# A convolution, attention and expert layer on eight cores: waits, copies and transfers placed anew

## The chip, the cores and the metric

One Trainium2 chip, eight of its cores. Each core computes one image of the batch and no core talks to another. The metric is the device time of the slowest core in microseconds (us). The program runs once per launch.

Of a core's engines TensorE (PE) multiplies matrices from SBUF into PSUM, VectorE (DVE) and ScalarE (ACT) read and write both memories, GpSimd (POOL) reads and writes SBUF, and SyncE (SP) issues transfers. Each engine runs its own instruction list in order; semaphores connect them.

## The reference

An image is 128 channels by 16 x 16 pixels. Three residual blocks follow each other:

```python
x = x + conv_attention(group_norm(x, 32 groups))
#   channel norm with gain g; q, k, v = depthwise3x3(conv1x1(.))
#   q = softmax over the 16 channels of a head * scale
#   k = softmax over the 256 pixels
#   ctx = k v^T per head;  out = conv1x1(silu(q ctx), w_out)
t = tokens(x)                       # 256 tokens of 128 channels
t = t + local_attention(layernorm(t))
#   8 heads; 16 window tokens attend over their chunks (softmax),
#   240 feature tokens attend over 17 neighbours (softmax) and
#   one window output (softmax over a chunk); output projection
t = t + experts(layernorm(t))
#   8 experts, hidden 512, exact gelu; top 2 by softmax of a gate;
#   sum over experts of weight * (gelu(t W1 + b1) W2 + b2)
```

Everything is float32. The eight experts are all computed for all tokens; the weights of those not chosen are zero.

## The kernel before, in words

The kernel holds channels on the 128 partitions and the 256 pixels in the free dimension, so most instructions work on 128 x 256. There is no loop over tiles: the network is unrolled once, and the lists of the five engines are written out by hand. What sets the order is the place of an instruction in its engine's list and the semaphore it waits for.

The front computes group means and variances with 1-column matmuls (L406, L407, L411), turns wq1 and wk1 with the identity (L409, L412), scales the centering matrix (L692) and applies it (L416), takes a variance (L419) and makes q, k, v by three products (L422 to L424). The depthwise convolutions of q and v are 18 matmuls each with diagonal matrices (L432, drawn by GpSimd at L817); that of k runs on VectorE (L899 to L913). Softmax of q is qmax, difference, exponential, sum, reciprocal and product (L925 to L937), with its intermediate in the SBUF tile qT.

A float32 matmul is two hardware matmuls, so a count in the profile is twice that of the code there. The experts are computed with float32r, one pass each: a value is split into a rounded high half and the low rest, and a product is three matmuls (`PASSES`). For the weights ScalarE rounds the high half (`high_weights`, L683) and GpSimd subtracts it (`low_weights`, L826): 16 halves of 128 x 512, w1 and w2 of eight experts. ScalarE makes them in gaps of its list: halves 0 to 12 before the gelus, 13 to 15 behind the last gelu of experts 2, 3 and 4 (L791). GpSimd's list is: constants, zeroed pads, diagonals, low_weights 0 to 13, the gate's small steps (L835 to L850), low_weights 14 and 15, sums into X2 (L860). The activations are split by VectorE (hs_split at L1031 and L1034, `high_tiles` and `low_tiles` for the hidden values).

TensorE's expert list is: expert 0's hidden tiles, the gate, expert 1's hidden tiles mixed with expert 0's output tiles, hidden(2), output(1), the transpose of the gate's weights (L651), then hidden(e) and output(e - 1). A hidden tile or output tile is three matmuls over 256 columns, a block of four tiles twelve. The gate weights go to DRAM and come back broadcast over partitions (L383, L386), and VectorE weighs each expert's output with them (L1061), the first one behind the first low tiles of expert 4.

SyncE's queue issues x, taps_w, attn_w, then eight experts of 514.5 KB each; ScalarE's queue issues conv_w, con (constants), and three small ones.

## Time and profile before

| what | value |
|---|---|
| median of 3 runs | 86.31 us (85.95 to 86.69) |
| profiled execution | 86.34 us |
| its span on the slowest core, core 3 | 84.6 us (cores: 82.5 to 84.6) |
| TensorE matmul / weight load busy | 64.6 us (76%) / 56.7 us (67%) |
| VectorE / ScalarE / GpSimd busy | 49.0 (58%) / 46.5 (55%) / 37.4 us (44%) |
| chain that ended last, by engine | PE 63%, ACT 11%, DVE 10%, DMA 8% |
| DMA | 6.67 MB, nearly all of it in the first 22 us |

The time is that of the whole execution as the device counts it; the span runs from the first to the last instruction of one core, so 1.7 us lie outside it. In a chain of waits each line is a piece of the span: an instruction that ran, or a transfer or a wait that the next one stood on. "PE bank L608 x12" are twelve matmuls of line 608 which follow each other. In a timeline the bracket tells how long the engine was idle before the instruction and what released it.

### The profile page before, as it was taken

Reading aid. Unit: us, or ns where it says so; the run is one execution under the profiler, and the core shown is the slowest. Engines: PE = TensorE matmul, PEld = TensorE weight load, DVE = VectorE, ACT = ScalarE, POOL = GpSimd, SP = SyncE. Lnnn points to the kernel's source line nnn. Section 1 sums busy time; section 2 is a strip of 40 time slices with the busy share of each in tenths; the row PEclk is TensorE's granted clock in tenths of the full one; section 3 lists DMA queues with packets and bytes.
Section 4 is the critical chain, followed back from the end, with each engine's and each line's share of the span. In section 5 each row is a group of like instructions: output and inputs, shape, how many; then the busy total and the mean of one; then the engine's idle time right before and its main releaser. Section 6 shows DMA issues by size and latency. Waiting matters only on the chain.

```text
span 84.6 us, 1727 instructions; the slowest of 8 cores (82.5 to 84.6 us)
## 1 busy us (share of the span) xinstructions
PE 64.6 (76%) x623; PEld 56.7 (67%) x623; DVE 49.0 (58%) x122; ACT 46.5 (55%) x109; POOL 37.4 (44%) x54
## 2 busy tenths in 40 slices
PE   0043579999998979999689579900699999999740
PEld 0043257999985756897476379900699999999630
DVE  2951024896872056847670769300764579999960
ACT  4100527891483707755994968890006999669100
POOL 4913992699965000003595500008710148876200
PEclk9999999999999999999999999997556999888888
DMA  0969999997000000000000000000000763000001
GB/s 11 192 171 268 286 306 333 325 335 286 31 8 0 0 0 0 4 8 0 4 8 0 0 0 0 8 0 0 0 0 4 114 254 128 8 4 0 0 0 62
DMA packets 2780, 6.67 MB, mean 79 GB/s; under 512 B 450, under 2 KB 979, under 8 KB 2772
## 3 DMA queue, kind: packets, MB, share of 16 engines
q1 hardware_dynamic: 2336, 6.01, 22.7%
q10 hardware_dynamic: 436, 0.56, 2.8%
q8 instruction: 5, 0.08, 0.4%
q14 instruction: 3, 0.02, 0.1%
HBM read 6.43 MB, written 0.14 MB: 78 GB/s over the span
## 4 chain that ended last, share of the span: by engine, by line
PE 63%; ACT 11%; DVE 10%; DMA 8%; issue 3%; POOL 2%; SPq 0%; DVEq 0%; ACTq 0%
PE bank L608 15%; PE bank L584 11%; PE bank L432 9%; DMA taps_w<-in_taps 8%; DVE hid_split_lo L1054 3%; DVE prod_y L1061 2%; DVE hs_split_lo L1034 2%; ACT L715 2%; POOL w_split_lo L826 1%; ACT hid L788 1%; PE bank L416 1%; PE bank L419 1%; PE bank L502 1%; PE bank L464 1%; ACT w_split_hi L683 1%
## 5 line engine op out<-in xcount | busy, mean ns | idle before, releaser
L826 POOL TENSOR_TENSOR w_split_lo<-expert,w_split_hi 128x512 fp32r<-128x512 f32 x16 | 20.6, 1303 | 34.5 <-ACT w_split_hi L683 34.4
L788 ACT ACTIVATE hid<-bank,expert 128x256 f32<-128x256 f32 x32 | 13.8, 477 | 9.8 <-PE bank L584 9.6
L608 PE MATMUL bank<-hid_split_hi,w_split_hi 128*128 128x256 f32 x32 | 10.2, 319 | 5.3 <-DVE hid_split_lo L1054 5.3
L1054 DVE TENSOR_TENSOR hid_split_lo<-hid,hid_split_hi 128x512 fp32r<-128x512 f32 (+1 forms) x19 | 12.4, 671 | 0.8 <-ACT hid_split_hi L790 0.6
L608 PEld LDWEIGHTS bank<-hid_split_hi,w_split_hi 128*128 128x128 f32 x32 | 6.9, 217 | 5.7 <-issue 5.6
L584 PE MATMUL bank<-hs_split_hi,w_split_hi 128*128 128x256 f32 x32 | 9.8, 308 | 0.8 <-DVE hs_split_hi L1031 0.8
L608 PE MATMUL bank<-hid_split_lo,w_split_hi 128*128 128x256 f32 x32 | 10.0, 314 | 0.0
L608 PE MATMUL bank<-hid_split_hi,w_split_lo 128*128 128x256 f32 x32 | 9.8, 307 | 0.0
L584 PE MATMUL bank<-hs_split_lo,w_split_hi 128*128 128x256 f32 x32 | 9.3, 301 | 0.7 <-DVE hs_split_lo L1034 0.7
L683 ACT ACTIVATE w_split_hi<-expert 128x512 fp32r<-128x512 f32 x16 | 9.5, 626 | 0.0
L584 PE MATMUL bank<-hs_split_hi,w_split_lo 128*128 128x256 f32 x32 | 9.5, 299 | 0.0
L584 PEld LDWEIGHTS bank<-hs_split_hi,w_split_hi 128*128 128x128 f32 x32 | 6.8, 214 | 1.1 <-issue 1.1
L608 PEld LDWEIGHTS bank<-hid_split_lo,w_split_hi 128*128 128x128 f32 x32 | 7.0, 219 | 0.2
L584 PEld LDWEIGHTS bank<-hs_split_lo,w_split_hi 128*128 128x128 f32 x32 | 6.6, 210 | 0.9 <-DVE hs_split_lo L1034 0.9
L608 PEld LDWEIGHTS bank<-hid_split_hi,w_split_lo 128*128 128x128 f32 x32 | 7.0, 219 | 0.0
L584 PEld LDWEIGHTS bank<-hs_split_hi,w_split_lo 128*128 128x128 f32 x32 | 6.8, 213 | 0.0
L790 ACT ACTIVATE hid_split_hi<-bank,expert 128x256 fp32r<-128x256 f32 x14 | 6.8, 483 | 0.0
L1045 DVE CAST hid_split_hi<-hid 128x512 fp32r<-128x512 f32 (+1 forms) x11 | 5.2, 475 | 2.5 <-ACT hid L788 2.5
L860 POOL TENSOR_TENSOR X<-X,prod_y 128x256 f32<-128x256 f32 x6 | 5.5, 917 | 1.6 <-DVE prod_y L1061 1.0
L432 PEld LDWEIGHTS bank<-diag,q_side 128*128 128x128 f32 x36 | 5.5, 240 | 0.2
L432 PE MATMUL bank<-diag,q_side 128*128 128x128 f32 x36 | 5.3, 320 | 0.0
L406 PE MATMUL bank<-mv,off_group 128*128 128x1 f32 x2 | 0.6, 348 | 5.0 <-DVE mv L879 5.0
(233 smaller groups left out, 137.7 us busy)
## 6 DMA issues: line engine op xcount, KB each, us to landing
expert<-in_expert SPq DMA_DIRECT2D x8, 514.5 KB, 12.2
share<-comb_rows SPq DMA_DIRECT2D x4, 256.0 KB, 5.0
con<-in_const ACTq DMA_DIRECT2D x1, 342.0 KB, 6.8
attn_w<-in_attn SPq DMA_DIRECT2D x1, 324.0 KB, 7.9
conv_w<-in_conv ACTq DMA_DIRECT2D x1, 199.0 KB, 3.4
taps_w<-in_taps SPq DMA_DIRECT2D x1, 137.0 KB, 6.4
X<-in_x SPq DMA_DIRECT2D x1, 128.0 KB, 3.2
out<-X SPq DMA_DIRECT2D x1, 128.0 KB, 1.7
```

The source lines that it names most:

```text
L432: t = mm(tile(out, half), neighbours(sides[x], x, y, half), tile(diag[m], 3 * n + y), start=(n == 0 and half == 0 and y == 0), stop=(n == ...
L584: return mm(P[f], tile(w_split[e][0][a], f), hs_split[b][:, :], start=(a, b) == PASSES[0], stop=(a, b) == PASSES[-1])
L608: t = mm(P[FT + e % Y_BANKS], tile(w_split[e][1][a], f), hid_split[e % 2][b][:, f * PIX:(f + 1) * PIX], start=(f == 0 and (a, b) == PASSES ...
L683: S(w_split[e][layer][0][:, :], raw_weight(e, layer), ACT.Copy).then_inc(w_hi, 1)
L715: nc.scalar.preload_act_table_set("silu_and_others")
L788: S(hid[e % 2][:, pixel], P[f], ACT.Gelu, bias=b1(e, f)).then_inc(gelu_done, 1)
L790: S(hid_split[e % 2][0][:, pixel], P[f], ACT.Gelu, bias=b1(e, f)).then_inc(gelu_hi, 1)
L826: G.tensor_tensor(w_split[e][layer][1][:, :], raw_weight(e, layer), w_split[e][layer][0][:, :].bitcast(F32), ALU.subtract).then_inc(w_read ...
L860: G.tensor_tensor(X2[:, :], X2[:, :], prod_y[e % Y_BANKS][:, :], ALU.add).then_inc(added, 1)
L1034: V.tensor_tensor(hs_split[1][:, :], hs[:, :], hs_split[0][:, :].bitcast(F32), ALU.subtract).then_inc(hs_lo, 1)
L1045: V.tensor_copy(hid_split[e % 2][0][:, part], hid[e % 2][:, part]).then_inc(hid_hi, 1)
L1054: V.tensor_tensor(low, hid[e % 2][:, part], high.bitcast(F32), ALU.subtract).then_inc(hid_lo, 1)
```

## The change

Queues: SyncE issues x, conv_w, experts 0 and 1, attn_w, con, then experts 2 to 7; ScalarE issues taps_w and the three small ones.

TensorE: `keep_clock` issues float32r matmuls over a zeroed tile `idle` into bank 7 and uses none of the results: 16 at the start, 2 behind the group means, 4 behind the variance (which moves ahead of the transposes of the weights), 3 behind the centering. One of four `local_bias` matmuls stays ahead of silu's product. In attention the transposes of pw and their copy come first, X1's centering moves behind the local scores, and vw's products move behind those that give the window output.

PSUM: the q softmax, the local softmax, and the feature tokens' window softmax stay in their PSUM banks until the division writes them to SBUF; qT is gone. hs is scaled in PSUM (P[6], new semaphore hs_scaled), its low half taken from there, and then copied to hs.

Weights: ScalarE makes halves 0 and 1 around the first side copies, 2 to 8 before the exponential of q, 9 behind that of k, 10 to 12 around silu, 13 and 14 in attention and 15 after the last variance. None is left among the gelus. GpSimd waits for aqs_ready ahead of low_weights 11 to 15 and has all 16 ahead of the gate's steps. It also computes off_group and center now, and zeroes the pads only once xs is ready. The silu table is loaded after the copy of vT; parbias is computed after context.

The diff, without the declarations of idle, the two new semaphores and qT's removal, and with shortened context:

```diff
--- before
+++ after
@@ -147,6 +147,7 @@
 eps = sb("eps", C, 1)
+idle = sb("idle", C, PIX, dtype=F32R)
 parbias = sb("parbias", C, 2)
@@ -373,9 +375,11 @@
     sp.dma_start(X[:, :], x_d).then_inc(x_in, 16)
-    sp.dma_start(taps_w[:, :], taps_d).then_inc(taps_in, 16)
-    sp.dma_start(attn_w[:, :], attn_d).then_inc(attn_in, 16)
+    sp.dma_start(conv_w[:, :], conv_d).then_inc(conv_in, 16)
     for e in range(NE):
+        if e == 2:
+            sp.dma_start(attn_w[:, :], attn_d).then_inc(attn_in, 16)
+            sp.dma_start(con[:, :], const_d).then_inc(const_in, 16)
         sp.dma_start(expert[e][:, :], expert_d[e]).then_inc(expert_in[e], 16)
@@ -401,19 +405,29 @@
+    def keep_clock(i, count):
+        for _ in range(count):
+            mm(P[i], idle[:, 0:C], idle[:, :], start=True, stop=True)
+    pe.wait_ge(idle_set, 1)
+    keep_clock(7, 16)
     pe.wait_ge(off_made, 1)
 ...
     mm(bank[1][:, 0:1], group, mv[:, 0:1], start=True, stop=True).then_inc(gmean_ready, 1)
+    keep_clock(7, 2)
+    pe.wait_ge(gspread_done, 1)
+    mm(bank[2][:, 0:1], group, gspread[:, :], start=True, stop=True).then_inc(gvar_ready, 1)
+    keep_clock(7, 4)
     pe.wait_ge(taps_in, 16)
     transpose(bank[3][:, 0:C], taps_w[:, 0:C], ident)
-    pe.wait_ge(gspread_done, 1)
-    mm(bank[2][:, 0:1], group, gspread[:, :], start=True, stop=True).then_inc(gvar_ready, 1)
     transpose(bank[3][:, C:2 * C], taps_w[:, TAP_COLS:TAP_COLS + C], ident).then_inc(turned_w, 1)
 ...
     mm(P[4], scaled_center[:, :], xs[:, :], start=True, stop=True).then_inc(centered, 1)
+    keep_clock(7, 3)
     pe.wait_ge(filled, 4)
@@ -470,11 +485,12 @@
     mm(P[0], ident, const("bandmask"), start=True, stop=True)
-    for g in range(NG):
-        local_bias(g)
+    local_bias(0)
     pe.wait_ge(silu_ready, 1)
 ...
     mm(P[7], conv_out_wt, silu[:, :], start=True, stop=True).then_inc(conv_done, 1)
+    local_bias(1)
+    local_bias(2)
@@ -486,9 +502,8 @@
-    pe.wait_ge(ak_raw_ready, 1)
-    mm(P[6], center, X1[:, :], start=True, stop=False)
+    local_bias(3)
@@ -514,25 +529,27 @@
     pe.wait_ge(hn_ready, 1)
+    pe.wait_ge(pw_exp, 1)
+    turn(bank[3], pw, TILES).then_inc(pwT_ready, 1)
+    shift_scores(0)
     for k in range(TILES):
 ...
     t.then_inc(v_proj, 1)
-    shift_scores(0)
-    pe.wait_ge(pw_exp, 1)
-    turn(bank[3], pw, TILES).then_inc(pwT_ready, 1)
     shift_scores(1)
-    pe.wait_ge(hwin_ready, 2)
-    for g in range(NG):
-        t = mm(bank[4][:, g * C:(g + 1) * C], tile(hwin, g), av_w, start=False, stop=True, skip_group_check=True)
-    t.then_inc(vw_proj, 1)
+    pe.wait_ge(ak_raw_ready, 1)
+    mm(P[6], center, X1[:, :], start=True, stop=False)
+    pe.wait_ge(aq_ready, 1)
+    mm(bank[5][:, 0:FEA], ident, const("wmask")[:, NW:], start=True, stop=False)
 ...
     t.then_inc(ow_ready, 1)
-    pe.wait_ge(aq_ready, 1)
-    mm(bank[5][:, 0:FEA], ident, const("wmask")[:, NW:], start=True, stop=False)
+    pe.wait_ge(hwin_ready, 2)
+    for g in range(NG):
+        t = mm(bank[4][:, g * C:(g + 1) * C], tile(hwin, g), av_w, start=False, stop=True, skip_group_check=True)
+    t.then_inc(vw_proj, 1)
     pe.wait_ge(aqs_ready, 1)
@@ -661,9 +678,8 @@
     S = nc.scalar.activation
-    act.dma_start(conv_w[:, :], conv_d).then_inc(conv_in, 16)
+    act.dma_start(taps_w[:, :], taps_d).then_inc(taps_in, 16)
     nc.scalar.preload_act_table_set("natural_log_exp_and_others")
-    act.dma_start(con[:, :], const_d).then_inc(const_in, 16)
     act.dma_start(key_valid[:, :], rows_d).then_inc(rows_in, 16)
@@ -702,24 +718,27 @@
+    high_weights(0, 1)
     side_copies(q_side, q_side_ready)
-    high_weights(0, 1)
+    high_weights(1, 2)
     side_copies(v_side, v_side_ready)
-    high_weights(1, 7)
+    high_weights(2, 9)
     act.wait_ge(qd_ready, 1)
-    S(qT[:, :], qT[:, :], ACT.Exp).then_inc(eq_ready, 1)
+    S(P[0], P[0], ACT.Exp).then_inc(eq_ready, 1)
     act.wait_ge(kmax_ready, 1)
     S(ek[:, :], k[:, :], ACT.Exp, bias=negkmax[:, :], accum_out=ksum[:, :]).then_inc(ek_ready, 1)
+    high_weights(9, 10)
     act.wait_ge(ekT_ready, 1)
     S(ekT[:, :], P[4], ACT.Copy).then_inc(ekT_copied, 1)
-    nc.scalar.preload_act_table_set("silu_and_others")
     act.wait_ge(vT_ready, 1)
     S(vT[:, :], P[2], ACT.Copy).then_inc(vT_copied, 1)
-    high_weights(7, 8)
+    nc.scalar.preload_act_table_set("silu_and_others")
+    high_weights(10, 11)
 ...
     nc.scalar.preload_act_table_set("natural_log_exp_and_others")
+    high_weights(11, 13)
@@ -739,42 +758,40 @@
         act.wait_ge(sl_shifted, half + 1)
-        S(local_weights(half), local_scores(half), ACT.Exp).then_inc(pl_exp, 1)
+        S(local_scores(half), local_scores(half), ACT.Exp).then_inc(pl_exp, 1)
 ...
+    act.wait_ge(pwT_ready, 1)
+    S(pwT[:, :], P[3], ACT.Copy).then_inc(pwT_copied, 1)
     local_exp(0)
 ...
     S(avn[:, :], P[7], ACT.Copy).then_inc(avn_ready, 1)
-    act.wait_ge(pwT_ready, 1)
-    S(pwT[:, :], P[3], ACT.Copy).then_inc(pwT_copied, 1)
     local_exp(1)
 ...
     S(vw[:, :], bank[4][:, :], ACT.Copy).then_inc(vw_ready, 1)
-    high_weights(8, 9)
+    high_weights(13, 14)
     act.wait_ge(pw_rec, 1)
 ...
     copy_local(0, P[2])
-    high_weights(9, 10)
     act.wait_ge(ws_bias, 1)
-    S(wn[:, NW:], bank[5][:, 0:FEA], ACT.Exp, bias=wbias[:, :], scale=prec[:, :], accum_out=wsum[:, :]).then_inc(ws_exp, 1)
+    S(bank[5][:, 0:FEA], bank[5][:, 0:FEA], ACT.Exp, bias=wbias[:, :], scale=prec[:, :], accum_out=wsum[:, :]).then_inc(ws_exp, 1)
     copy_local(1, P[4])
-    high_weights(10, 11)
+    high_weights(14, 15)
 ...
             S(to, pv, ACT.Copy, scale=parity[:, h2:h2 + 1]).then_inc(ready, 1)
-    high_weights(11, 12)
 ...
     rsqrt(2, rstd3, P[4])
-    high_weights(12, 13)
+    high_weights(15, 16)
@@ -788,8 +805,6 @@
                 S(hid_split[e % 2][0][:, pixel], P[f], ACT.Gelu, bias=b1(e, f)).then_inc(gelu_hi, 1)
-            if e in (2, 3, 4) and f == FT - 1:
-                high_weights(2 * NE - 5 + e, 2 * NE - 4 + e)
             if (e, f) == (1, 1):
@@ -807,9 +822,13 @@
                     pattern=[[GSIZE, GROUPS], [0, GSIZE]], compare_op=ALU.is_ge, fill=0.0, base=GSIZE - 1, channel_multiplier=-1).then_inc(group_made, 1)
+    pool.wait_ge(ident_made, 1)
+    pool.wait_ge(group_made, 1)
+    G.tensor_tensor(off_group, ident, group, ALU.subtract).then_inc(off_made, 1)
+    G.tensor_scalar(center, ident, 1.0 / C, None, ALU.subtract).then_inc(center_made, 1)
+    pool.wait_ge(xs_ready, 1)
     for t in (*q_side, kpad, *v_side):
         G.memset(t[:, :], 0.0).then_inc(pads_zeroed, 1)
-    pool.wait_ge(ident_made, 1)
     for m, taps in ((0, q_taps), (1, v_taps)):
@@ -829,7 +848,9 @@
     G.tensor_copy(wn[:, 0:NW], const("pick")).then_inc(pick_ready, 1)
-    low_weights(2, 2 * NE - 2)
+    low_weights(2, 11)
+    pool.wait_ge(aqs_ready, 1)
+    low_weights(11, 2 * NE)
@@ -849,8 +870,6 @@
-    low_weights(2 * NE - 2, 2 * NE)
@@ -867,10 +886,7 @@
     V.memset(mean, 1.0 / C).then_inc(filled, 1)
-    dve.wait_ge(ident_made, 1)
-    V.tensor_scalar(center, ident, 1.0 / C, None, ALU.subtract).then_inc(center_made, 1)
-    dve.wait_ge(group_made, 1)
-    V.tensor_tensor(off_group, ident, group, ALU.subtract).then_inc(off_made, 1)
+    V.memset(idle[:, :].bitcast(F32), 0.0).then_inc(idle_set, 1)
@@ -926,24 +942,24 @@
     dve.wait_ge(qmax_ready, 1)
-    V.tensor_tensor(heads(qT[:, :]), heads(P[0]), per_head(qmax), ALU.subtract).then_inc(qd_ready, 1)
+    V.tensor_tensor(heads(P[0]), heads(P[0]), per_head(qmax), ALU.subtract).then_inc(qd_ready, 1)
     dve.wait_ge(fold_made, 1)
 ...
     dve.wait_ge(eq_ready, 1)
-    V.tensor_reduce(qsum[:, :], heads(qT[:, :]), AX.X, ALU.add).then_inc(q_norm, 1)
+    V.tensor_reduce(qsum[:, :], heads(P[0]), AX.X, ALU.add).then_inc(q_norm, 1)
     dve.wait_ge(q_norm, 1)
 ...
     dve.wait_ge(q_norm, 2)
-    V.tensor_tensor(heads(qn[:, :]), heads(qT[:, :]), per_head(qrec), ALU.mult).then_inc(qn_ready, 1)
+    V.tensor_tensor(heads(qn[:, :]), heads(P[0]), per_head(qrec), ALU.mult).then_inc(qn_ready, 1)
     dve.wait_ge(ek_ready, 1)
     V.reciprocal(krec[:, :], ksum[:, :]).then_inc(krec_ready, 1)
-    dve.wait_ge(const_in, 16)
-    V.tensor_scalar(parbias[:, :], const("parscale"), col("bq"), None, ALU.mult).then_inc(parbias_ready, 1)
     dve.wait_ge(qc_ready, 1)
     V.tensor_copy(qc[:, :], P[5]).then_inc(qc_copied, 1)
+    dve.wait_ge(const_in, 16)
     dve.wait_ge(krec_ready, 1)
 ...
     V.scalar_tensor_tensor(context[:, :], bank[6][:, 0:C], krec[:, :], const("ctxmask"), ALU.mult, ALU.mult).then_inc(ctx_masked, 1)
+    V.tensor_scalar(parbias[:, :], const("parscale"), col("bq"), None, ALU.mult).then_inc(parbias_ready, 1)
@@ -977,7 +993,7 @@
         dve.wait_ge(pl_exp, half + 1)
-        V.tensor_reduce(lsum[:, first:last], local_weights(half), AX.X, ALU.add).then_inc(pl_sum, 1)
+        V.tensor_reduce(lsum[:, first:last], local_scores(half), AX.X, ALU.add).then_inc(pl_sum, 1)
@@ -986,7 +1002,7 @@
         dve.wait_ge(pl_rec, half + 1)
-        V.tensor_tensor(local_weights(half), local_weights(half), per_query(lrec, half), ALU.mult).then_inc(pl_ready, 1)
+        V.tensor_tensor(local_weights(half), local_scores(half), per_query(lrec, half), ALU.mult).then_inc(pl_ready, 1)
@@ -1015,7 +1031,7 @@
     dve.wait_ge(ws_rec, 1)
-    V.tensor_scalar(wn[:, NW:], wn[:, NW:], wrec[:, :], None, ALU.mult).then_inc(mix_ready, 1)
+    V.tensor_scalar(wn[:, NW:], bank[5][:, 0:FEA], wrec[:, :], None, ALU.mult).then_inc(mix_ready, 1)
@@ -1029,9 +1045,11 @@
     V.tensor_tensor(hs_split[0][:, :], P[6], rstd3[:, :], ALU.mult).then_inc(hs_hi, 1)
-    V.tensor_tensor(hs[:, :], P[6], rstd3[:, :], ALU.mult).then_inc(hs_ready, 1)
-    dve.wait_ge(hs_ready, 1)
-    V.tensor_tensor(hs_split[1][:, :], hs[:, :], hs_split[0][:, :].bitcast(F32), ALU.subtract).then_inc(hs_lo, 1)
+    V.tensor_tensor(P[6], P[6], rstd3[:, :], ALU.mult).then_inc(hs_scaled, 1)
+    dve.wait_ge(hs_hi, 1)
+    dve.wait_ge(hs_scaled, 1)
+    V.tensor_tensor(hs_split[1][:, :], P[6], hs_split[0][:, :].bitcast(F32), ALU.subtract).then_inc(hs_lo, 1)
+    V.tensor_copy(hs[:, :], P[6]).then_inc(hs_ready, 1)
```

## Rows read from the trace of the kernel before

**Rows 1.** Chain of waits of core 3, the front: start us, us, what.
```profile
1.23 6.44 DMA taps_w<-in_taps
...
9.58 1.21 PE bank L416 x2
...
14.23 0.85 PE bank L424 x2
15.09 5.13 PE bank L432 x36
...
20.66 2.68 PE bank L432 x24
...
24.00 1.28 ACT L715
```
**Rows 2.** Timeline of core 3: start us, us, engine, line, operation, out<-in, [idle before].
```profile
5.68 0.22 DVE L882 SCALAR_TENSOR_TENSOR gspread<-bank,mv 128x1 f32<-128x1 f32 x1 [0.83 <-PE bank L406]
```
**Rows 3.** Chain of waits of core 3, the middle.
```profile
28.14 1.08 PE bank L464 x8
...
31.53 0.43 PE bank L482 x2
```
**Rows 4.** Timeline of core 3, attention and the way to the experts.
```profile
39.52 1.29 POOL L826 TENSOR_TENSOR w_split_lo<-expert,w_split_hi 128x512 fp32r<-128x512 f32 x1 [11.99 <-ACT w_split_hi L683]
39.63 1.43 DVE L989 TENSOR_TENSOR sl<-sl,lrec 128x224 f32<-128x224 f32 x1
...
47.33 0.41 DVE L1032 TENSOR_TENSOR hs<-bank,rstd 128x256 f32<-128x256 f32 x1
47.49 1.28 ACT L780 ACT_TABLE_LOAD   x1
...
47.77 1.33 DVE L1034 TENSOR_TENSOR hs_split_lo<-hs,hs_split_hi 128x256 fp32r<-128x256 f32 x1
...
49.58 2.45 ACT L788 ACTIVATE hid<-bank,expert 128x256 f32<-128x256 f32 x6 [0.81 <-PE bank L584]
```
**Rows 5.** Windows of core 3: stretch, length, busy us of each engine, granted clock, DMA.
```profile
54.20:60.00 5.80, 1.02 (x10) 0.85 (x8) 0.96 (x3) 2.82 (x7) 2.38 (x6) 0.85 0.01 3
60.00:64.90 4.90, 4.90 (x23) 4.84 (x24) 2.61 (x7) 0.88 (x2) 1.30 (x4) 0.50 0.01 2
```
**Rows 6.** Timeline of core 3, around TensorE's idle stretch.
```profile
52.77 0.18 DVE L1091 TENSOR_TENSOR gate_eq<-gate_order,con 128x32 f32<-128x32 uint32 x1
...
57.17 1.26 POOL L826 TENSOR_TENSOR w_split_lo<-expert,w_split_hi 128x512 fp32r<-128x512 f32 x1 [8.34 <-ACT w_split_hi L683]
```
**Rows 7.** Chain of waits of core 3, the experts.
```profile
62.24 0.21 PE bank L651
...
65.45 1.41 PE bank L608 x12
...
74.21 1.61 PE bank L608 x12
```
**Rows 8.** The page's part 6, DMA issues: KB, median us from issue to landing.
```profile
conv_w<-in_conv ACTq DMA_DIRECT2D x1, 199.0 KB, 3.4
```
**Rows 9.** Tile expert in the window 6.0 to 6.9, core 3: expert 4's transfer.
```profile
L379 SPq DMA_DIRECT2D expert<-in_expert x1: 925/925/925, 6.0 to 6.0; - x1
...
DMA to landing us min/median/max: 12.8/12.8/12.8
```
**Rows 10.** Tile share in the window 64.0 to 64.3, core 3: the first share transfer.
```profile
L386 SPq DMA_DIRECT2D share<-comb_rows x1: 339/339/339, 64.2 to 64.2; - x1
...
DMA to landing us min/median/max: 4.2/4.2/4.2
```
**Rows 11.** Windows of core 3, VectorE alone: length, busy us, granted clock, DMA.
```profile
69.50:79.40 9.90, 9.76 (x17) 0.85 0.10 35
```
**Rows 12.** The page's part 2, 40 slices of 2.1 us: granted TensorE clock in tenths.
```profile
PEclk9999999999999999999999999997556999888888
```
**Rows 13.** Windows of core 0, columns as in rows 5.
```profile
41.40:44.70 3.30, 3.30 (x9) 2.57 (x9) 0.12 (x1) 1.15 (x4) 1.82 (x2) 0.50 0.00 0
```

9 lines of the change are left out of this document (5 added, 4 removed).

## The prediction

> **What bounds the kernel now.** I read the chain of waits of core 3, the slowest, from its start, then the timeline beside its non-TensorE pieces, then the windows of the stretch where TensorE stands idle. The profiled execution took 86.34 us, its span 84.6; I add 1.7 to a span. The median of the runs, 86.31, is the same to 0.03, so the sum is made against either.
>
> The reader should see five places. At the front the chain stands on the transfer of taps_w until 7.67 [rows 1], although gspread, which the group variance needs, is ready at 5.90 [rows 2]: the variance matmul is queued behind the taps transpose. Then TensorE runs at its lower level: a fp32 pair over 256 columns costs 0.85, the same pair 0.43 at 31.5 [rows 1, 3]. In the middle four bias matmuls (L464, 1.08) stand ahead of the silu product [rows 3]. Before the experts VectorE takes 1.43 and 1.33 for tensor_tensors with two SBUF operands while GpSimd rounds weights, against 0.41 with a PSUM source during the same kind of GpSimd work [rows 4]. The largest: from 54.2 to 60 TensorE is busy 1.02 us [rows 5], since the gate's GpSimd steps, for which VectorE has gate_eq at 52.95, are queued behind low_weights, and that sat idle 8.34 us for a w_split_hi that ScalarE makes only after expert 2's gelus [rows 6]. After it, 23 matmuls take 4.90 at granted clock 0.50 [rows 5], 0.213 each, against 1.41 for 12, 0.117 each [rows 7].
>
> **Front.** taps_w goes first on ScalarE's queue, where conv_w now lands in 3.4 us [rows 8]; conv_w takes taps_w's place. Even at taps_w's 7.67 it would be in time: after the change its readers are the copy of first_w and VectorE's v_w scaling, wanted at about 7.8. Sixteen dummies start once idle is filled (about 1.6) and at 0.213 last to 5.0, when the group mean matmuls start today (gspread at 5.68, rows 2, is one such step later). They may hold the group mean 0 to 0.3 up; I take 0.1. The variance matmul then issues near 6.1, not after 7.67 plus a transpose, about 8.0. off_group and center move to GpSimd: by the w_split_lo row, 1.26 for 512 columns [rows 6], 128 columns cost 0.3 to 0.5 each; it is done near 3.3, X has not landed. The seven memsets now wait for xs_ready, 6.3; q diagonals follow them at about 8.5 to 10.9, needed one by one from 11.4: hidden. L416 starts at 7.7, not 9.58 [rows 1]: **1.9**.
>
> Clock: the records grant 1.00 all along here, but the durations show the lower level, and the rate rose inside the q depthwise: 36 matmuls took 5.13 where 24 take 2.68 [rows 1], so 36 would take 4.0 (1.1 less). With the array kept busy from 1.6 and every later gap filled (2, 4 and 3 dummies), I take it as raised by L416. Then L416 and L419 save 0.5 each; of the three first products (0.85 each) 1.3 goes but q_side's rstd then ends last, so 1.1. Sum **3.2**. The bounds are 0 (no earlier rise) and 3.2.
>
> The silu table load (1.28, to 25.28) leaves vT's copy, which TensorE has ready at 24.9 (20.66 + 2.68, 0.2 of transposes, 12 x 0.112): **0.4** [rows 1]. It then ends with high_weights(10, 11) about when lin_ready comes: a tie, 0 to 0.3 lost.
>
> What is late next: ScalarE now converts high_weights(2, 9) before the q exponential, and the ninth half needs expert 4, issued at 6.0 and landed 12.8 later, at 18.8 on this core [rows 9]. The bytes ahead of it are the same ones (attention weights and constants only change places with experts 0 and 1), so it lands alike; the two that moved back land near 12, and their first readers, the folded weights' products and GpSimd's pick copy, come after 15. Conversion 0.6, q exponential and ek about 1.1 more: ek at 20.4; the ek transposes and the last 12 depthwise matmuls (0.112 each, rows 1) give vT at 22. Without that wait, 25.3 - 1.9 - 3.2 - 0.4 gives 19.8. I take 21.7 (expert 4 a little earlier without the constants' queue beside it): 1.9 handed back, **front 3.6**, bounds 1.9 and 5.5.
>
> **Middle.** One bias matmul instead of four before silu's product: 3/4 of 1.08 is **0.8** [rows 3]; two fall into the wait for sq2, one into the wait for ak. high_weights(11, 13), about 1.1 after the table load of 1.28, end as the variance arrives; a tie again. L491 leaves a wait and goes to the dense attention part: +0.4, a pair [rows 3]; vw's four products now stand ahead of the window scores: 0 to +0.5. In return local_divide(1) reads PSUM and costs 0.4 instead of 1.43 [rows 4], and ScalarE has no weight half ahead of the window exponential. gout, plT, exponential and plT are then its own chain, 1.7 long instead of 2.2. Net **0**, bounds -0.6 to +0.6. The in-place PSUM softmaxes cost what the SBUF ones did (0.4 an instruction); qn is relieved but not on the path. GpSimd's new wait for aqs_ready holds low_weights(11, 16), 5 x 1.27 = 6.4; the last half is made by ScalarE before the gelu table load and so is done at about 44.3 in the new time.
>
> hs_split_lo takes 0.42 rather than 1.33, from PSUM, though hs_scaled (0.41) still precedes it; gate's hs copy comes behind, and the gate matmuls want it 2 us later. The first gelu, 49.58, could come 0.9 earlier; the gelu table load, begun at 47.49 and moved by nothing, ends at 48.77 [rows 4], so **0.8**. To here 5.2: first gelu at 44.4.
>
> **Experts.** With GpSimd free from 44.3, the gate's first GpSimd steps run when gate_eq is there, about 47.7 [rows 6]: 3.4 us of slack. VectorE's reciprocal and first low tiles of expert 1 follow at 48.4 to 49.4, and TensorE comes for them at 49.8 (1.02 busy from 54.2, less the 5.2 and the drain; rows 5); the idle stretch goes, save 0.3 for gate_comb, and so does its low clock. The gate transpose, 62.24 [rows 7], comes at 51.0: 5.2 from before, 4.8 idle less those 0.3, and 12 matmuls at 0.117 instead of 0.213, 1.2, with the transpose's own 0.1 beside it: 5.8 to 6.0. I take **6.0**.
>
> From there two chains. TensorE: 11 blocks of 12 at 1.61 [rows 7], 17.7, reach 69.0; at 1.41, 66.8. VectorE: share is issued 1.9 after the transpose and lands in 4.2 [rows 7, 10], so the first weighing can start at 57.1; today's stretch from it to the last low tile is 9.9 us with VectorE busy 9.76 [rows 11], less 0.4 for a w_split_lo no longer in its way: 66.6. After 79.4 the span has 5.2 left, 2.0 of it the last block and its start, 3.2 the weighing, the sum and the store. So VectorE's chain ends at 71.8, TensorE's slower case at 69.0 + 3.2 = 72.2, and I take 72.3. Sum: 3.6 + 0.8 + 0 + 0.8 + 6.0 + 1.1 = 12.3, and 86.34 - 12.3 = **74.0**.
>
> **A rule that speaks against it.** The last quarter of the span is granted 0.8 [rows 12], and a block then takes 1.61 rather than 1.41 [rows 7]. It came some 12 us after dense work resumed at 60; with no pause it would come sooner in the stage. The Trainium skill, TensorE: Matmul & The Clock Gate, section Seeing it yourself, says that a die with three cores in dense matmuls is held at 13/16 of its clock while the load lasts. By that rule the saved pause is partly paid with a slower clock. The trace agrees in the level, the 8s of that row. My 69.0 goes by such blocks; at 1.41 TensorE would end at 66.8 and VectorE's 71.8 would be the span, 0.5 less.
>
> **Rivals.**
> 1. *The front clock does not rise before the depthwise.* For: gaps of 0.3 us stay at the two gathers, the dummies are only 16, and in today's front much of 9.6 to 15 was busy without a rise. The 3.2 goes, of which 1.9 was hidden behind expert 4; with 0.2 for dummies in the way, +1.5: 75.5. Chance 0.17.
> 2. *The clock takes more later.* 13/16 from the first expert tile on costs 60 further matmuls x 0.017 = 1.0; and a 1.2 GHz stretch like core 0's at 41.4 to 44.7 [rows 13] costs up to 1.65 on the slowest core. +2.6: 76.6. The skill's rule above is the first half of it. Chance 0.18.
> 3. *The weights wait grows.* If expert 4 comes later with eight cores' transfers starting alike, or the three ScalarE ties are all lost, +1 to +2: 75.5. Chance 0.1.
> 4. *Slower than before.* TensorE falls to 1.2 GHz in the short gaps before the experts and stays there: 192 expert matmuls at 0.213 end at 44.4 + 40.9 = 85.3, and 3.2 and 1.7 give 90.2. It decides once 128 matmuls (12.3 / 0.096) run low. Against it: today's low stretch ended 4.9 us after work resumed [rows 5]. Chance 0.03.
> 5. *The edits do not take effect*: GpSimd is held elsewhere (aqs_ready late by over 3.3 us) and the gate's wait stays, while the front gains: 86.3 - 5.2 = 81. Chance 0.03. With the front's gains eaten too, within 1%: 0.02.
>
> **How the numbers follow.** The forecast, 74.0 (72.2 to 75.2 by its bounds), has 0.47. The range 72.0 to 77.8 takes it and rivals 1 to 3 and leaves out about 0.2: 4, 5, a front at its best bound and unpriced mishaps. One per cent, 0.9 us, is what a measurement can tell. Faster 0.95, within 1% 0.02, slower 0.03.
>
> **What would show it.** L416 near 7.7 with a first pair of 0.43 (steps one and two); ScalarE's idle time on expert 4 before the q exponential, vT's copy at 21 to 22; silu's product right behind one bias matmul; L989 and hs_split_lo at about 0.4; first gelu at 44 to 45, straight behind its table load; no TensorE pause over 0.5 us among the experts and no granted 0.50 there; share landing at 57. The prediction is wrong if TensorE still waits for low tiles at expert 1, if the front's pairs keep 0.85 to the depthwise, or if the clock drops below 0.8 within the experts.

## The result, and the profile after

The changed kernel took 80.0 us (median of four; 79.34 to 81.1), the kernel before 86.13 beside it: ratio 0.927, 95% interval 0.919 to 0.935. It is 6.1 us faster by these medians and 6.3 by the ratio, where 12.3 us were forecast, and 2.2 us above the range. In some executions, whatever the kernel, the cores of one die are granted a lower clock and the time is longer: all ratios here leave these out (81.1 is one), and a dash in place of a ratio means that too few others were left. The profiled execution took 79.34 us; its span on the slowest core, core 4, is 77.6, so 1.7 lie outside it as before.

Spans by core first, because they differ here by 6 us where they differed by 2 before:

```profile
core 0: 75.5 us, clock 0.966
core 1: 73.4 us, clock 0.985
core 2: 74.6 us, clock 0.999
core 3: 74.3 us, clock 0.977
core 4: 77.6 us, clock 0.934
core 5: 75.3 us, clock 0.977
core 6: 71.4 us, clock 0.992
core 7: 74.9 us, clock 0.977
```

The chain of waits of core 4, from the front to the experts (start us, us, what):

```profile
8.00 0.68 PE bank L429 x2
...
11.53 4.26 PE bank L446 x36
...
22.27 5.45 DVE parbias L962
28.07 0.44 DVE sq L967
28.55 1.22 PE bank L496 x2
29.77 0.85 PE bank L498 x2
...
34.95 1.75 PE bank L517 x120
...
57.85 1.40 PE bank L601 x12
```

The start of the front is near its forecast of 7.7: L429 (L416 before, at 9.58 in [rows 1]) starts at 8.00. In the experts the idle stretch of [rows 5] is gone: a block of twelve takes 1.40, and from the first expert tile to the gate's transpose TensorE is busy 8.04 of 8.60 us (last window below). In between stands one instruction of VectorE, parbias, an operation on 128 x 2 elements, with 5.45 us. After it fp32 pairs take 0.85 (L498) and more, the price they had at the lower level of the clock in [rows 1]. The page's part 2 of the same kernel, 40 slices of 1.9 us, and the windows of core 4 (stretch, length, busy us of each engine, granted clock, DMA share, GB/s) agree:

```profile
PEclk9999999999999955555899999999999999999999
```
```profile
21.90:27.60 5.70, 3.53 (x16) 2.17 (x14) 5.69 (x2) 3.86 (x6) 5.70 (x5) 0.95 0.00 0
27.60:37.20 9.60, 8.64 (x139) 6.62 (x140) 4.55 (x15) 3.20 (x8) 2.58 (x3) 0.50 0.01 3
...
48.60:57.20 8.60, 8.04 (x62) 7.58 (x62) 6.75 (x28) 7.64 (x18) 4.21 (x9) 1.00 0.01 2
```

The 5s stand where the attention runs. In the first window TensorE is busy 3.53 of 5.70 us; then its clock is granted at 0.50 for 10.2 us. Who held parbias is read from the timelines of VectorE and GpSimd, core 4:

```profile
21.91 0.35 DVE L961 SCALAR_TENSOR_TENSOR context<-bank,krec,con 128x128 f32<-128x128 f32 x1 [0.64 <-PE bank L474]
22.18 5.53 DVE L962 TENSOR_SCALAR parbias<-con,conv_w 128x2 f32<-128x2 f32 x1
27.63 0.41 DVE L965 COPY xc<-bank 128x256 f32<-128x256 f32 x1
```
```profile
6.55 0.97 POOL L831 MEMSET q_side<- 128x290 f32 x3 [2.91 <-DVE xs L900]
...
13.92 0.13 POOL L839 MEMSET sl<- 128x32 f32 x1
14.00 2.51 POOL L845 TENSOR_TENSOR w_split_lo<-expert,w_split_hi 128x512 fp32r<-128x512 f32 x2
16.45 0.20 POOL L850 COPY wn<-con 128x16 f32<-128x16 f32 x1
16.61 11.09 POOL L845 TENSOR_TENSOR w_split_lo<-expert,w_split_hi 128x512 fp32r<-128x512 f32 x9
```

The reader should see three things. xc, on which the attention waits, is queued behind parbias and starts 0.08 us before parbias' listed end. GpSimd's nine low halves run without a gap from 16.61 to 27.70, and parbias ends when they do. And that run begins at 14.00 because everything of GpSimd's list ahead of it stood 2.91 us on xs. On the eight cores parbias took 4.50, 3.53, 4.47, 0.29, 5.53, 4.48, 1.10 and 3.61 us; the six long ones all end at the end of GpSimd's run.

Core 6, where it took 1.10, shows what the forecast had described: vT's copy at 21.10 (forecast 21.7), first gelu at 43.86 (44.4), the gate's transpose at 51.14 (51.0), span 71.4 (72.3). It is the fastest core, and the forecast was for the slowest. Core 3, the other one that was not held, took 74.3: its clock was granted at 0.50 from 40.4 to 43.8. So the stall is not all that separates the cores.

```profile
22.65 1.10 DVE L962 TENSOR_SCALAR parbias<-con,conv_w 128x2 f32<-128x2 f32 x1
```

### The profile page after: what moved, and what is told of

It is laid out like the page before. It is cut to its first block, busy times and chain, and to the rows that moved or that the text cites. A ratio compares the mean times of both kernels' runs of the same rounds, so it can differ in the third digit from the quotient of the medians.

```text
span 77.6 us, 1782 instructions; the slowest of 8 cores (71.4 to 77.6 us)
## 1 busy us (share of the span) xinstructions
PE 65.7 (85%) x648; PEld 58.2 (75%) x648; DVE 48.1 (62%) x122; ACT 46.7 (60%) x109; POOL 38.5 (50%) x56
## 4 chain that ended last, share of the span: by engine, by line
PE 62%; DVE 19%; ACT 7%; POOL 4%; issue 4%; DVEq 0%; ACTq 0%
PE bank L446 11%; PE bank L625 10%; PE bank L601 9%; DVE parbias L962 7%; PE bank L411 6%; DVE hid_split_lo L1072 4%; PE bank L517 2%; DVE prod_y L1079 2%; PE bank L496 2%; PE bank L404 2%; PE bank L509 1%; PE bank L504 1%; ACT rstd L690 1%; PE bank L551 1%; DVE hid_split_hi L1063 1%
## 5 line engine op out<-in xcount | busy, mean ns | idle before, releaser
L1072 DVE TENSOR_TENSOR hid_split_lo<-hid,hid_split_hi 128x512 fp32r<-128x512 f32 (+1 forms) x19 | 12.3, 664 | 0.5 <-ACT hid_split_hi L807 0.3
L625 PE MATMUL bank<-hid_split_hi,w_split_hi 128*128 128x256 f32 x32 | 9.2, 287 | 0.7 <-DVE hid_split_lo L1072 0.7
L601 PE MATMUL bank<-hs_split_hi,w_split_hi 128*128 128x256 f32 x32 | 9.0, 285 | 0.8 <-DVE hs_split_hi L1047 0.8
L625 PE MATMUL bank<-hid_split_lo,w_split_hi 128*128 128x256 f32 x32 | 9.2, 286 | 0.0
L625 PE MATMUL bank<-hid_split_hi,w_split_lo 128*128 128x256 f32 x32 | 8.9, 279 | 0.0
L411 PE MATMUL bank<-idle 128*128 128x256 f32 x25 | 5.9, 400 | 1.7 <-DVE idle L889 1.7
L625 PEld LDWEIGHTS bank<-hid_split_hi,w_split_hi 128*128 128x128 f32 x32 | 6.0, 188 | 0.9 <-issue 0.9
L411 PEld LDWEIGHTS bank<-idle 128*128 128x128 f32 x25 | 5.1, 289 | 1.7 <-DVE idle L889 1.7
L625 PEld LDWEIGHTS bank<-hid_split_lo,w_split_hi 128*128 128x128 f32 x32 | 6.0, 188 | 0.2
L625 PEld LDWEIGHTS bank<-hid_split_hi,w_split_lo 128*128 128x128 f32 x32 | 6.0, 188 | 0.0
L962 DVE TENSOR_SCALAR parbias<-con,conv_w 128x2 f32<-128x2 f32 x1 | 5.5, 5532 | 0.0
## 6 DMA issues: line engine op xcount, KB each, us to landing
expert<-in_expert SPq DMA_DIRECT2D x8, 514.5 KB, 10.9
```

Source lines behind the costliest of these rows:

```text
L411: mm(P[i], idle[:, 0:C], idle[:, :], start=True, stop=True)
L601: return mm(P[f], tile(w_split[e][0][a], f), hs_split[b][:, :], start=(a, b) == PASSES[0], stop=(a, b) == PASSES[-1])
L625: t = mm(P[FT + e % Y_BANKS], tile(w_split[e][1][a], f), hid_split[e % 2][b][:, f * PIX:(f + 1) * PIX], start=(f == 0 and (a, b) == PASSES ...
L962: V.tensor_scalar(parbias[:, :], const("parscale"), col("bq"), None, ALU.mult).then_inc(parbias_ready, 1)
L1072: V.tensor_tensor(low, hid[e % 2][:, part], high.bitcast(F32), ALU.subtract).then_inc(hid_lo, 1)
```

## Experiments

Times are medians; "before" was 85.9 to 86.4 beside each. Each run starts from the changed kernel unless it says otherwise. The kernel of the first experiment, the changed one with parbias on GpSimd, is the base of several others and is called A. "Held" is said of a VectorE operation that lasts until GpSimd's whole run of low halves is over; "let in" of one that gets done while the run goes on.

| kernel | us | ratio to before (95%) |
|---|---|---|
| changed | 80.0 | 0.927 (0.919 to 0.935) |
| A: parbias on GpSimd | 75.70 | 0.880 (0.876 to 0.884) |
| parbias at its old place | 83.65 | two executions |
| GpSimd pauses for parbias | 79.09 | - |
| before + weights part | 78.76 | 0.916 (0.912 to 0.919) |
| A, no dummies | 75.74 | 0.881 (0.878 to 0.884) |
| A, three halves back | 82.14 | 0.954 (0.948 to 0.961) |
| A, softmaxes in SBUF | 83.94 | - |
| A, same operation into PSUM added | 76.24 | 0.886 (0.881 to 0.890) |
| A, expert 4 late | 75.19 | 0.872 (0.867 to 0.876) |
| the same + dummies in attention | 74.71 | 0.866 (0.860 to 0.871) |
| A, loads issued as before | 74.62 | 0.863 (0.858 to 0.868) |
| combined | 74.11 | 0.856 (0.852 to 0.860) |
| A, softmaxes in SBUF, no dummies | 87.46 | - |
| A, softmaxes in SBUF, loads as before | 83.19 | - |
| A, softmaxes in SBUF, GpSimd's front as before | 76.19 | one execution |
| before + weights part, parbias on GpSimd | 79.99 | one execution |
| changed, GpSimd's xs wait out | 75.12 | 0.871 (0.866 to 0.877) |

### Where parbias runs

**A, parbias made by GpSimd** behind its copy of pick, ahead of the run of low halves:
```diff
             G.tensor_copy(wn[:, 0:NW], const("pick"))...
+            G.tensor_scalar(parbias[:, :], const("parscale"), col("bq"), None, ALU.mult)...
-            V.tensor_scalar(parbias[:, :], const("parscale"), col("bq"), None, ALU.mult)...
```


> The changed kernel with one instruction moved: parbias (128 x 2) is computed by GpSimd behind its pick copy instead of by VectorE behind context. Theory S (VectorE's SBUF-to-SBUF tensor_scalar cannot start while GpSimd's unbroken run of low_weights lasts, and TensorE, waiting for xc and sq behind it, then loses its clock): VectorE copies xc at 24 to 26 on every core instead of 27.6, no granted 0.50 between 25 and 40 on the cores that had it from 27 to 37, slowest span 72 to 73, time 73.5 to 75, a gain of 5 to 6.5 us over the changed kernel's 80.0. Rival C (the clock falls by itself in the attention part, whatever VectorE does, and that is the loss): 2 to 3 us gained, time 77 to 78, granted 0.50 stays on several cores. Rival P (parbias is only where the wait shows; VectorE would wait there for another thing): no change, 80.

75.70 us, 4.3 less, where 73.5 to 75 and a gain of 5 to 6.5 were expected: xc came at 24.7 to 25.6 on seven cores and at 27.0 on the slowest, and the stretches at 0.50 from 27 and 28 us were gone. But three cores had one from 38.8 to 40.6 on, and the slowest span was 74.7, not 72 to 73. On core 4 of this kernel nothing stands between context and xc but TensorE's products:

```profile
22.66 0.35 DVE L962 SCALAR_TENSOR_TENSOR context<-bank,krec,con 128x128 f32<-128x128 f32 x1 [0.64 <-PE bank L474]
25.34 0.42 DVE L965 COPY xc<-bank 128x256 f32<-128x256 f32 x1 [2.33 <-PE bank L490]
```
From context to xc are 2.68 us, against 5.72 in the changed kernel on the same core (3.0 more). From xc to aq are 2.65 against 3.96, from aq to hs_split_lo 15.2 against 17.3: the low clock cost 3.4 more. vT had been 0.7 earlier there, so 3.0 + 3.4 - 0.7 = 5.7 of the 5.9 us between the two spans of core 4 (77.6 and 71.7). The stall is the larger part of the miss of 6.0: 4.3 us of the median, and with it out the time lies in the range. Of the other 1.7, core 5, A's slowest, shows two signs: its vT's copy came at 23.07, behind late expert weights, and it was granted 0.50 from 40.6 to 44.0.

**parbias on VectorE at its old place**, behind krec:
```diff
+            V.tensor_scalar(parbias...)      # behind krec, ahead of qc
             V.tensor_copy(qc[:, :], P[5])...
-            V.tensor_scalar(parbias...)      # behind context
```


> The changed kernel with parbias back at its old place in VectorE's list, ahead of the copy of qc. Theory S: the same instruction waits just as long or longer, since the same run of low_weights covers it (it would start at 19.5 and end near 26 to 27.7); now qc, context and silu stand behind it too, so the time is 80 to 83. Rival M (the move behind context was the mistake): the instruction takes 1.2 us or less, as in the kernel before, and the time is 74 to 75.

83.65 us (82.77 and 84.53). parbias took 0.35 to 1.27 us on seven cores, whose spans are 72.0 to 72.8, and 7.66 on core 7, whose span is 81.1. Cores 1 and 7, each with GpSimd's run:

```profile
16.14 11.10 POOL L845 TENSOR_TENSOR w_split_lo<-expert,w_split_hi 128x512 fp32r<-128x512 f32 x9
19.55 0.35 DVE L957 TENSOR_SCALAR parbias<-con,conv_w 128x2 f32<-128x2 f32 x1
...
16.61 11.05 POOL L845 TENSOR_TENSOR w_split_lo<-expert,w_split_hi 128x512 fp32r<-128x512 f32 x9
20.03 7.66 DVE L957 TENSOR_SCALAR parbias<-con,conv_w 128x2 f32<-128x2 f32 x1
27.60 0.41 DVE L959 COPY qc<-bank 128x256 f32<-128x256 f32 x1
```
One core in eight sets the time. The time is what the theory said, but its mechanism showed on one core only. Core 1 asked 3.41 us into the run and was let in after 0.35, core 7 asked 3.42 into it and was held: to within 0.01 us the moment of asking doesn't decide. The old place is not the cure.

**GpSimd pauses**: it waits for parbias behind three of the low halves.
```diff
-            low_weights(2, 11)
+            low_weights(2, 5)
+            pool.wait_ge(parbias_ready, 1)
+            low_weights(5, 11)
```


> The changed kernel with one wait more in GpSimd's list: after low_weights 0 to 4 it waits for parbias_ready, then makes 5 to 10. Parbias stays on VectorE where the change put it. Theory S: parbias takes 0.1 to 0.3 us, xc comes at 24 to 26, time 74 to 76 (low_weights 5 to 10 end near 30 and may cost a little with the key bias additions at 31). Rival P: parbias or its neighbour is late all the same, 80.

79.09 us, a miss. parbias took 0.22 on all cores, but the low halves that were put off now run beside the attention's VectorE work. On core 4:

```profile
30.77 1.35 DVE L983 TENSOR_SCALAR ak<-ak_raw,conv_w 128x256 f32<-128x256 f32 x1
...
32.18 0.70 PE L509 MATMUL bank<-ak,qwin 128*128 128x256 f32 x2 [1.78 <-DVE ak L983]
```
ak took 1.35 on all eight cores, against 0.35 in A, and TensorE's score products stand 1.78 us on it (0.22 in A). The hold-up moved to other operations, and on every core the clock was then granted at 0.50 for 3.4 us or more, from 30.7 to 33.3 on.

**The kernel before with the weights part alone** (the halves' new places, GpSimd's wait for aqs):

> The kernel before with only the weights part of the change: ScalarE's 16 halves all ahead of the gelus, GpSimd's low_weights all ahead of the gate with the wait for aqs_ready. Step 'experts' of the prediction: the 4.8 us idle stretch and the low clock after it go, 6 us. Theory S adds that parbias, at its old place with GpSimd now running without a break, takes 3 to 6 us instead of 1.2 and holds qc back, so the net gain is 1 to 4 us: 82 to 85. Without that effect the gain would be 6 us or more, 80 or less.

78.76 us, below the whole change. The expectation for it failed: parbias took 1.16 on all eight cores although GpSimd's run is as unbroken there. So an unbroken run is not enough to hold VectorE to its end; something else of the change is needed. Alone, the weights part is worth 7.2 us.

### Which operations are held

**The same operation, written to PSUM**, in parbias' place, parbias itself on GpSimd:
```diff
-            V.tensor_scalar(parbias[:, :], const("parscale"), col("bq"), None, ALU.mult)...
+            V.tensor_scalar(bank[1][:, 0:2], const("parscale"), col("bq"), None, ALU.mult)
```


> The changed kernel with parbias made by GpSimd; in its place VectorE runs the same 128x2 operation on the same two SBUF inputs, but writes it to two dead columns of PSUM. Theory S1 (VectorE is kept out by GpSimd's run only where an operation reads and writes SBUF alone): 0.2 to 0.5 us on all 8 cores, 75.3 to 76.3 us. Rival S2 (an operation whose inputs are both in SBUF is kept out, wherever it writes): 1 to 8 us on most cores, 79 to 82 us as the changed kernel.

76.24 us, and 0.21 us on all eight cores, all inside GpSimd's run. Core 4:

```profile
16.91 11.11 POOL L845 TENSOR_TENSOR w_split_lo<-expert,w_split_hi 128x512 fp32r<-128x512 f32 x9
23.12 0.21 DVE L963 TENSOR_SCALAR bank<-con,conv_w 128x2 f32<-128x2 f32 x1
```
Engine, inputs, shape and moment are those of parbias in the changed kernel, where six of eight were held; the output's memory differs, and GpSimd makes one small operation more ahead of its run.

**The softmaxes back in SBUF** (the q, local and window softmax and hs as in the kernel before, on A):

> The changed kernel with parbias on GpSimd, and the q softmax, the local softmax, the window softmax and hs in SBUF again as in the kernel before (the placement of everything else stays). Theory of the prediction (the softmaxes' move is worth nothing net on the path, hs about 0.8 us before the first gelu): 76.0 to 76.8 us, hs_split_lo in about 1.4 us where it was 0.4. Rival (VectorE's operations on two SBUF operands now meet GpSimd's unbroken run of low halves, as parbias did): single operations of 1.5 to 5 us on qT or sl, spans of 74 to 77 on some cores, 78 to 80 us. Second rival (the move is worth nothing at all): 75.3 to 76.0 us.

83.94 us: the first rival, and beyond its 78 to 80. qn, a tensor_tensor on two SBUF operands, was 7.29 to 8.91 us on seven cores and 1.16 on core 7, whose span is 72.6 where the others' are 80.8 to 82.3. Core 0:

```profile
19.09 0.25 DVE L952 RECIPROCAL qrec<-qsum 128x16 f32<-128x16 f32 x1
19.38 8.71 DVE L954 TENSOR_TENSOR qn<-qT,qrec 128x256 f32<-128x256 f32 x1
```
So the softmaxes and hs in PSUM are worth 8.2 us in this kernel, most of it qn, though 0.8 in the sum against the one before, where qn took 0.45 to 1.21. They protect qn from a hold-up that the change itself brings. The reductions and reciprocals beside it, SBUF to SBUF too, kept 0.25 to 0.42.

### What made GpSimd's run hold them

Three kernels start from the one with the softmaxes in SBUF, since qn is a sensitive probe, and undo one part of the front each (what is read is qn on eight cores of one execution, not the time); a fourth adds GpSimd's parbias to the weights-only kernel.

**Without the dummies:** 

> The kernel with the softmaxes in SBUF and parbias on GpSimd (83.94 us, qn 7.3 to 8.9 us on seven cores and 1.16 on one), without the dummies. Read on all eight cores: the duration of qn. Theory D (the dummies' earlier front moves qn to where GpSimd's run holds it): qn 0.4 to 1.6 on all eight cores, 76 to 77 us. Rival (the dummies have nothing to do with it): qn of 6 to 9 us on most cores, 83 to 85 us.

qn was 7.86 to 8.26 us on four cores, 0.93 to 1.30 on four.

**Loads issued as before:** 

> The same start, with the issue of the loads as in the kernel before. Theory Q (when ScalarE's high halves come, by when the experts land, decides whether GpSimd's run is such that VectorE gets in): qn 0.4 to 1.6 on all cores, 75 to 77 us. Rival: 6 to 9 us on most, 82 to 84 us.

8.05 to 8.89 on three cores, 0.45 to 1.52 on five. Both expectations were missed in each of the two: fewer cores are held than the seven before, but neither part decides whether any is.

**GpSimd's front list as before:**
```diff
-            G.tensor_tensor(off_group, ...)      # both back on VectorE
-            G.tensor_scalar(center, ...)
-            pool.wait_ge(xs_ready, 1)            # ahead of the seven memsets
```


> The same start, with GpSimd's front list as in the kernel before: no wait for xs ahead of the memsets, center and off_group by VectorE. GpSimd's run then starts as soon as ScalarE's halves allow. Theory G (GpSimd comes to its run late, so that none of the waits on a high half is still open; where it follows ScalarE closely VectorE is let in): qn 0.4 to 1.6 on all cores, 76 to 78 us. Rival: 6 to 9 us on most, 82 to 84 us.

76.19 us, and qn 0.46 to 1.54 on all eight cores, against 83.94.

**Weights part with parbias on GpSimd:** 

> The kernel before with only the weights part of the change (78.76 us; qn 0.44 to 1.55 and parbias 1.16 on all eight cores inside GpSimd's unbroken run), with parbias by GpSimd ahead of that run. Theory P (the small tensor_scalar ahead of the run changes how the run holds VectorE): qn 6 to 9 us on some cores, 84 us and more. Rival (it's harmless): qn as without it, 78 to 79 us, since parbias' 1.16 on VectorE was hidden in the wait for the q transposes.

79.99 us in one execution, qn 0.45 to 1.42: harmless, the rival, though 1 us above its time.

Up to here GpSimd had stood idle for 0.88 us or more ahead of its first low half on 32 cores (the kernel before, the two that add the weights part to it, and the one with GpSimd's front as before), and no operation was held there; where it came to the low halves without an idle moment, 21 of 40 were (the changed kernel, parbias at its old place, and the three with the softmaxes in SBUF and the xs wait). That pointed to one line of the change.

**The changed kernel, GpSimd's wait for xs out**, and nothing else:
```diff
             G.tensor_scalar(center, ident, 1.0 / C, None, ALU.subtract)...
-            pool.wait_ge(xs_ready, 1)
             for t in (*q_side, kpad, *v_side):
```


> The changed kernel as it is (parbias on VectorE at its new place), with one line taken out: GpSimd's wait for xs ahead of its memsets, which then run from 3 us on. GpSimd is then done with its diagonals early and stands idle for ScalarE's first high half. Theory G (where GpSimd idled ahead of its first low half, VectorE was let in at the next boundary on 32 of 32 cores; where it didn't, it was held on 21 of 40): parbias 0.3 to 1.6 us on all eight cores, 75.2 to 76.5 us. Rival (the idle time is not what decides; the form or place of parbias is): parbias 3.5 to 5.5 us on most cores, 79 to 81 us.

75.12 us (74.82 to 75.40): 4.9 us for one line. It is 0.6 below A, but the two intervals overlap. Core 4:

```profile
3.59 0.90 POOL L830 MEMSET q_side<- 128x290 f32 x3
...
13.63 11.10 POOL L844 TENSOR_TENSOR w_split_lo<-expert,w_split_hi 128x512 fp32r<-128x512 f32 x9
```
```profile
22.61 0.91 DVE L961 TENSOR_SCALAR parbias<-con,conv_w 128x2 f32<-128x2 f32 x1
25.02 0.42 DVE L964 COPY xc<-bank 128x256 f32<-128x256 f32 x1 [1.50 <-PE bank L490]
```
The run starts 3 us earlier and ends at 24.7 instead of 27.7. parbias took 0.22 to 0.91 us on seven cores and 2.42 on core 2, again to the end of the run, now hidden: xc waits for TensorE until 25.1 there. On four cores (1, 4, 6, 7) it was let in while the run went on, and two of these (4, 7) had come to the low halves without an idle moment, while core 2 had 0.33 us of one and was held; on the other three the run was over or just ending. So what the line costs is settled, 4.9 us, and the theory of the idle moment is not. The wait put the run 3 us later, so that a held parbias ends at 27.0 to 27.7; without it the one held parbias ends at 25.1, when xc can start anyway. What decides between held and let in stays open.

### What the other parts are worth

**No dummies**, on A:
```diff
-            keep_clock(7, 16)                # and the 2, 4 and 3 further on
-            V.memset(idle[:, :].bitcast(F32), 0.0).then_inc(idle_set, 1)
```


> The changed kernel with parbias on GpSimd (75.7 us, most cores' spans 71.6 to 72.8), without the 25 fp32r dummies of the front and the memset they read. Theory F (the dummies raise the clock early and are worth what the front's fp32 blocks lose without them): the clock rises at 13 to 17 us again as in the kernel before, L446 starts later by the blocks of conv_diag and centring at half clock, 1.3 to 3.2 us on every core; 77.0 to 78.9 us. Rival (the front waits on the taps and on VectorE anyway, the clock there is hidden): spans stay at 72 and the time at 75.3 to 76.2.

75.74 against 75.70: nothing, the rival. The theory's mechanism is there: the first recorded rise of the clock came at 11.7 to 15.1 us instead of 4.6 to 11.1. Two things take its worth away. The first is in the chain of waits of its slowest core, core 4:

```profile
6.77 12.22 DMA expert<-in_expert
19.01 0.63 ACT w_split_hi L694
19.92 0.52 ACT ek L724 x2
```
ScalarE stands on expert 4 ahead of q's exponential; vT's copy is at 21.7 to 22.9 with the late clock and at 20.8 to 23.1 with the early one. In A the chain of four of the eight cores, the slowest among them, stands on expert 4's transfer too.

The second is that the dummies hold up what they are to speed up. Core 4 of the changed kernel, then of the one without dummies, from the statistics mv to the group means:

```profile
3.97 0.18 DVE L895 BATCH_NORM_AGGREGATE mv<-stats 128x2 f32<-128x6 f32 x1
5.25 0.42 PE L417 MATMUL bank<-mv,off_group 128*128 128x1 f32 x2
...
3.87 0.18 DVE L890 BATCH_NORM_AGGREGATE mv<-stats 128x2 f32<-128x6 f32 x1
4.20 0.56 PE L415 MATMUL bank<-mv,off_group 128*128 128x1 f32 x2 [4.20 <-DVE mv L890]
```
Without dummies the means follow mv's start by 0.33 on all eight cores; in the changed kernel by 0.78 to 1.28, so the dummies cost 0.45 to 0.95. The first pair comes at 6.9 to 7.6 without them and at 7.2 to 8.2 with them.

**Three halves back** among the gelus of experts 2 to 4, low halves 14 and 15 behind the gate's steps, on A:

> The changed kernel with parbias on GpSimd, and the last three weight halves (13, 14, 15) back among the gelus of experts 2, 3 and 4, their low halves 14 and 15 behind GpSimd's gate steps; halves 0 to 12 stay early. Theory E (the stall and the low clock of experts 4 to 6 come from these three halves): the span grows by 6.0 us, to about 78 on most cores, 81 to 82.5 us, with PE waiting 2 to 3 us in the experts for a low half. Rival (the gain came from the gelus' table load and the earlier halves; these three only cost their own 3 x 0.5 us on ScalarE): 76 to 77.5 us.

82.14 us, 6.4 more (forecast 6.0). The windows of core 0 show the old picture, TensorE busy 1.48 of 6.00 us, then busy throughout and for a part of it (to 60.3) at the lower level:

```profile
50.00:56.00 6.00, 1.48 (x7) 1.51 (x8) 1.88 (x6) 1.63 (x5) 3.40 (x9) 0.79 0.00 0
56.00:62.00 6.00, 6.00 (x36) 5.94 (x36) 3.50 (x7) 3.04 (x7) 0.43 (x2) 0.64 0.18 26
```

**Expert 4's halves behind vT's copy**, on A:
```diff
-            high_weights(2, 9)               # ahead of q's exponential
+            high_weights(2, 8)
...
+            high_weights(8, 11)              # behind vT's copy and the silu table load
```


> The changed kernel with parbias on GpSimd (75.7 us), and ScalarE's halves 8, 9 (expert 4) and 10 made behind vT's copy instead of ahead of q's exponential and of ekT's copy. Theory W (the early clock of the front is hidden because ScalarE waits for expert 4, which lands at 19.0 to 19.7, ahead of q's exponential; without dummies the kernel took 75.74 us as well): vT's copy comes 0.5 to 1.5 us earlier on every core (19.9 to 21.5 where it was 20.8 to 23.1), and the time falls by as much, 74.2 to 75.2 us. Rival (the v convolution waits on GpSimd's diagonals or on k's taps on VectorE anyway): vT stays at 21 to 23, 75.3 to 76.2 us. A rival on the other side: the halves made late no longer fit ahead of silu, whose wait on ScalarE then costs 0.5 to 1 us, 76.3 to 77 us.

75.19 us, 0.5 below A, the two intervals just touching. vT came at 20.2 to 21.7, but from context to xc it took 3.14 instead of 2.68: three halves don't fit ahead of silu. These 0.46 us were given back, so both the theory and its rival on the other side were at work.

**The same with six dummies ahead of the local outputs:** 

> The same with six fp32r dummies in TensorE's 0.78 us wait for ScalarE's copy ahead of the local outputs, written to PSUM columns that are dead there. Theory C (the 3.4 us at half clock from 39 to 41 us on, on three of the eight cores, come from the little that TensorE does in and behind that wait, and are worth 1.0 to 1.6 us on the slowest core): no core shows a granted clock of 0.50 between 38 and 46 us, 73.2 to 74.5 us. Rival (six dummies are too little or in the wrong place): the stretches stay on three cores or so and the time is that of the kernel without them within 0.4 us.

74.71 us. No core fell to 0.50 between 38 and 46 us, where two did without them and three in A, for 3.4 us each. It missed the expected 74.5 by 0.2, and the difference between the two kernels, 0.5 us, is inside their intervals. That the stretches are gone is read from eight cores of one execution, and the next kernel shows none either, without these dummies; so that the dummies remove them is not shown.

**Loads issued as before**, on A: taps and attention weights on SyncE's queue, conv_w and con on ScalarE's:

> The changed kernel with parbias on GpSimd, and the issue of the loads as in the kernel before: taps and attention weights by SyncE ahead of the experts, conv_w and con by ScalarE. Theory Q (the taps' landing held the front's chain in the kernel before, 1.9 us of the prediction's sum): taps land near 7.5 us instead of 2.9, L429 starts near 9.6 instead of 8.2, and the time grows by what expert 4's wait doesn't hide, 76.2 to 77.6 us. Rival (all of it is hidden under expert 4, as the front's clock was): 75.4 to 76.1 us.

74.62 us, 1.1 faster than A: outside both expectations. The taps land at 7.4 and L429's pair still starts at 7.8: with the taps' transposes behind the variance product in TensorE's list, their late landing costs nothing. What gives the 1.1 is open. Expert 4 is issued at 5.86 instead of 7.27 and lands at 18.3 instead of 19.7 on the slowest core of each; but on the cores whose chains show it, it lands at 17.5 to 19.0 (seven cores), in A at 17.4 to 17.8 on three and 19.7 on the slowest. And no core fell to 0.50 from 38 to 46 us here, where three did in A.

**Combined**: the loads as before, halves 8 and 9 behind vT's copy, 10 and 11 behind silu, 12 in ScalarE's wait for vw, six dummies, parbias on GpSimd:

> What the runs so far point to, in one kernel: the changed kernel with parbias on GpSimd, the loads issued as in the kernel before (74.62 us alone), expert 4's halves 8 and 9 behind vT's copy, halves 10 and 11 behind silu, half 12 in ScalarE's wait for vw (so that silu isn't late by 0.46 us, as it was with three halves ahead of it), and six fp32r dummies ahead of the local outputs. Theory (the savings add): vT's copy at 19.8 to 21.0 us, context to xc in 2.7 us rather than 3.14, no half clock from 38 to 46 us, 73.3 to 74.3 us. Rival (expert 4's wait and the attention's clock already cost nothing once the loads go as before; the slowest core is set by the late rise of the front's clock on some cores): 74.3 to 75.0 us.

74.11 us (73.57 to 74.86), ratio 0.856 (0.852 to 0.860): 7 to 8% below the changed kernel and the lowest of all, 12.3 us below the one before. That this is the gain that was forecast is chance: it is another kernel. Against the loads alone (74.62) the intervals overlap.

## Why the prediction was right or wrong

The sign was right and the time was wrong: 74.0 forecast, 80.0 measured, range to 77.8.

**The step that failed** is in "Front": "The seven memsets now wait for xs_ready, 6.3; q diagonals follow them at about 8.5 to 10.9, needed one by one from 11.4: hidden." The wait was followed to the diagonals and no further. They were hidden (8.65 to 11.0, as said). Everything behind them in GpSimd's list was put off as well, and the run of nine low halves with it, to 27.7. The second half of the same step is that parbias, which the diff moves from behind krec to behind context, ahead of xc, is in no term of the sum: "Middle" came to 0.8 and net 0, with xc taken to start when TensorE was ready. Its price there was 3.0 us of waiting and 3.4 of low clock on core 4; 4.9 us of the median by the run without the wait. The row that should have warned was already quoted for another purpose, [rows 4]: tensor_tensors with two SBUF operands at three times their price beside GpSimd. The prediction used it for a gain alone. Core 3 of the kernel before had a row for parbias too, 1.17 where it takes 0.22 undisturbed:

```profile
23.49 1.17 DVE L941 TENSOR_SCALAR parbias<-con,conv_w 128x2 f32<-128x2 f32 x1
```
By it a moved parbias would have been priced at about 1.2, hidden in the 2.3 us that VectorE waits for TensorE ahead of xc. That it can cost more than one of GpSimd's operations no row of before showed.

**Front, taps wait (1.9):** 1.6 on core 4 (L429 at 8.00; 7.7 forecast), and wrong in part of its cause. The order in TensorE's list brings it; the transfers' new places bring nothing, and with the old ones the time was 1.1 lower, for a reason that is open.

**Front, clock (3.2):** the level rose early, as taken, with 0.68 for the first pair on core 4 (0.43 forecast), on five cores before 6.6 us and on three at 11. The sum kept 1.3 of the 3.2, with 1.9 handed back; it was worth nothing, since taking the dummies out left the time at 75.74. The hold-up of the group means, taken as 0.1, was 0.45 to 0.95 on the eight cores of the changed kernel, and expert 4 sets vT on the slowest core of A and on that of the kernel without dummies. **Silu table load (0.4):** no run of its own; vT's copy now precedes the load.

**Middle:** without the stall, context to xc fell from 3.34 on core 3 before to 2.68 on core 6 (0.7 of the 0.8), and aq to hs_split_lo took 15.2 in both. The net 0 of "Middle" was right as a difference to before, but hid that the softmaxes in PSUM now avert a hold-up of qn by 7 to 8.5 us. **hs (0.8):** hs_split_lo took 0.42, and the first gelu came straight behind its table load.

**Experts (6.0):** 6.4 measured. From the first gelu to the gate's transpose are 7.28 on core 6 (6.6 forecast), 0.7 more; from there to the end 20.3 (21.3 forecast), 1.0 less. A block took 1.40 and not [rows 7]'s 1.61, which by the prediction's own sum makes 0.5 of that, as VectorE's chain would then be the longer one; the rest was not traced.

**The rule.** Only cores 0 and 1 of the changed kernel were granted 0.81, for 4.7 us each, and the blocks of core 4 ran at 1.40 throughout, where before the last quarter stood at 8s [rows 12]. The Trainium skill, TensorE: Matmul & The Clock Gate, section Seeing it yourself, says that a die with three cores in dense matmuls goes to 13/16 as a whole and stays there while the load lasts. This execution disagrees: two of a die's four cores were granted 0.81, and for 4.7 us only. The prediction's 69.0 for TensorE's end, at 1.61 a block, was pessimistic by that.

**The rivals.** None was the case. Number 2 (a 1.2 GHz stretch on the slowest core) came nearest: 3.4 us stretches came at 40 to 42 us on two cores and at 28 on two, and one of 10.2 us on core 4, which was set off by the stall and which its price of 1.65 did not cover. Number 3's wait was 0.4 us on expert 4 on core 4; on the slowest core of A ScalarE's waits for expert weights came to 3.2 in all. With parbias out of the way the kernel takes 75.7, between the forecast and these two.

**What would have shown it.** The list looked for L429, vT and ScalarE's wait, silu, hs, the gelu and the experts, and held on core 6. It had nothing between silu's product and L989, and that is where the 5.5 us went.

## What to carry to other kernels

Where a change gives one engine a new wait, follow its list to the next long unbroken run, not to the next consumer, and ask what the moved run will now lie beside; here one line was worth 4.9 us. Keep elementwise VectorE operations that read and write SBUF alone off the critical chain while GpSimd runs back to back: write to PSUM, or let GpSimd do the small one. And before paying for an earlier front with dummies, look for what it will wait for next (here expert 4's transfer) and for when the first real matmul could start (here 0.45 to 0.95 us before the dummies let it).

## What the runs showed of the hardware

A tensor_scalar of VectorE on 128 x 2 with SBUF on both sides, 0.22 us while GpSimd waited, took up to 7.66 us beside nine GpSimd operations of 1.27 us, and a 128 x 256 tensor_tensor up to 8.91 instead of 0.42: it was either let in at the next boundary between two of GpSimd's operations (at most 1.6 us) or held to the end of the run, and which of the two could differ between cores of one execution that asked at the same point of the run. The same operation with its output in PSUM took 0.21 on eight of eight cores; a reduction (0.42) and a reciprocal (0.25) within SBUF beside the run were not longer. The Trainium skill, SBUF — State Buffer, section SBUF: two separate sides, describes an exclusive lock on a port pair shared by the two engines, held for a whole instruction. The cases of up to 1.6 us agree with it; the held cases go beyond it. By one instruction of 1.27 us parbias would have been hidden ahead of xc, and the kernel would have taken some 75 to 76, an estimate from A and from the run without the xs wait.
